# Token tile 3's sum over states: scaled on ScalarE, added by accumulating DMAs

### What is the reference?

```python
# scan block: N = 16 states
proj = x @ x_proj_w.T + x_proj_b
dt_r, Bm, C = split(proj, [64, 80])
dt = softplus(dt_r @ dt_proj_w.T + dt_proj_b)
dA = exp(dt x A);  dBX = (dt * x) x Bm          # [b, l, d, n]
h[l] = dA[l] * h[l-1] + dBX[l]                  # along the tokens
y = einsum('bldn,bln->bld', h, C)               # sum over the 16 states

x = x + 0.5 * ffn(layernorm(x))   # ffn: sigmoid(xr @ W_r.T) * (relu(xk @ W_k.T)**2 @ W_v.T)
x = x + scan_block(layernorm(x))
x = x + 0.5 * ffn(layernorm(x))
```

### What does the change do?

The sum over states of token tile 3 leaves VectorE. ScalarE multiplies the turned tile by C into `scaled_h` (two buffers), five phases after the scan, and GpSimd issues a DMA that adds this tile to `xs`; each such DMA waits until the one of the state before has landed. A small GpSimd instruction stands ahead of each. Smaller edits: the row loads of B go one state at a time; `dt_r` and `bc_t` become one tile `proj`, written by one ScalarE instruction instead of two; the gate product is written in place in `gate`; two pieces of the timetable and the slots of some statistics move.

```diff
-ORDER = (some("K1", 0, 3) + some("R1", 0, 0, 1, 2, 3)
-         + some("T2", 2, 0) + some("V1", 0, 0) + some("T2", 2, 1) + some("V1", 0, 1) + some("T2", 2, 2)
+ORDER = (some("K1", 0, 2, 3) + some("R1", 0, 0, 1, 2, 3)
+         + some("V1", 0, 0) + some("T2", 2, 0) + some("V1", 0, 1) + some("T2", 2, 1) + some("T2", 2, 2)
...
-         + some("K1", -1, 0, 1, 2))
+         + some("K1", -1, 0, 1))
...
-STATS_SLOT = 6
+STATS_SLOT = 7
+SCALE_LATER = 5
+TILE = TT - 1
...
+    for n in range(N):
+        give_pool(PHASES + TT * n + TILE + SCALE_LATER + 1, "Y", n)
...
-                    for group in range(2, N // BG):
-                        sp.wait_ge(dbx_ready, count(it, dbx_ready, N * (it.i - 1) + BG * (group - 1)))
-                        load_b(it.i - 1, group)
+                    for n in range(2, 12):
+                        sp.wait_ge(dbx_ready, count(it, dbx_ready, N * (it.i - 1) + n - 1))
+                        load_b(it.i - 1, n)
...
+            def add_column(it, j, n):      # GpSimd
+                if n == 0:
+                    pool.wait_ge(normed[2], count(it, normed[2], TT * (j + 1)))
+                else:
+                    pool.wait_ge(*column_landed(it, j, n - 1))
+                pool.wait_ge(*tile_read(it, j, n * TT + TILE))
+                pool.tensor_tensor(paced[:, n], ones[:], ones[:], ALU.mult)
+                pool.dma_start(xs[:, j % RING, TILE], scaled_h[:, n % 2], accum_op=ALU.add).then_inc(
+                    column_added[n % 2], 16)
...
+            def scale_column(it, j, unit):      # ScalarE
+                m, t = unit // TT, unit % TT
+                if m == 0:
+                    act.wait_ge(*read_through(it, j, "C", 0))
+                if m >= 2 or j > 0:
+                    act.wait_ge(*column_landed(it, *((j, m - 2) if m >= 2 else (j - 1, N + m - 2))))
+                act.wait_ge(h_turned, count(it, h_turned, N * TT * j + unit + 1))
+                act.activation(scaled_h[:, m % 2], h_tok[:, unit % 2], ACT.Copy,
+                               scale=bc_tok[:, j % 2, t, N + m:N + m + 1]).then_inc(scaled, 1)
...
-                    if phase >= SUM_LATER and it.has(1):
-                        sum_column(it, it.i - 1, phase - SUM_LATER)
-                    if phase < SUM_LATER and it.has(2):
-                        sum_column(it, it.i - 2, phase - SUM_LATER + PHASES)
+                    unit = (phase - SUM_LATER) % PHASES
+                    lag = 1 if phase >= SUM_LATER else 2
+                    if it.has(lag) and not on_scalar(unit):
+                        sum_column(it, it.i - lag, unit)
```

More of the change, by code:

```diff
@@ L36 @@
 RING = 4
-BG = 2
 PER_BATCH = 4
@@ L43, with on_scalar, vector_units @@
 PHASES = 4 * N
+SCALE_LATER = 5
+TILE = TT - 1
+SCALED = N
+def on_scalar(unit):
+    return unit % TT == TILE
+def vector_units(unit):
+    return sum(not on_scalar(u) for u in range(unit))
 def some(piece, lag, *ks):
     return [(piece, k, lag) for k in ks]
-ORDER = (some("K1", 0, 3) + some("R1", 0, 0, 1, 2, 3)
-         + some("T2", 2, 0) + some("V1", 0, 0) + some("T2", 2, 1) + some("V1", 0, 1) + some("T2", 2, 2)
+ORDER = (some("K1", 0, 2, 3) + some("R1", 0, 0, 1, 2, 3)
+         + some("V1", 0, 0) + some("T2", 2, 0) + some("V1", 0, 1) + some("T2", 2, 1) + some("T2", 2, 2)
          + some("V1", 0, 2) + some("T2", 2, 3) + some("V1", 0, 3)
@@ L61 @@
          + some("T1", -1, 2) + some("V2", 2, 2) + some("T1", -1, 3) + some("V2", 2, 3)
-         + some("K1", -1, 0, 1, 2))
+         + some("K1", -1, 0, 1))
 PE_COST = {"T": 0.8, "Z": 0.5, "C": 0.3, "V": 0.25}
 PE_STEPS = {"T": 1, "Z": 1, "K": DG, "R": DG, "V": 3 * DG, "P": DG, "C": 1, "D": 1}
-ACT_STEPS = {"T": 2, "Z": 1, "K": 3, "R": 1, "V": 0, "P": 2, "C": 1, "D": 2}
+ACT_STEPS = {"T": 2, "Z": 1, "K": 3, "R": 1, "V": 0, "P": 1, "C": 1, "D": 2}
 LATER = dict(T=0, Z=1, K=1, R=1, V=0, P=1, C=0, D=0, mix=1)
 LOGARITHMS = 4
-STATS_SLOT = 6
+STATS_SLOT = 7
 KIND = {"1": 0, "2": 1, "Z": 2}
@@ L125, in timetable @@
             read_at[p, k] = give_pool(at, "A" + p[1], k)
-    for kind, at in (("2", 2 * PHASES + SUM_LATER), ("Z", read_at["V1", TT - 1] + 1), ("1", -PHASES + 4 * STATS_SLOT)):
+    for n in range(N):
+        give_pool(PHASES + TT * n + TILE + SCALE_LATER + 1, "Y", n)
+    for kind, at in (("2", 2 * PHASES + SUM_LATER + 3), ("Z", read_at["V1", TT - 1] + 1), ("1", -PHASES + 4 * STATS_SLOT)):
         for s in range(2 * TT + 1 if kind == "1" else TT + 1):
@@ L212, in macaron_kernel @@
         w_x = sb("w_x", [P, DG, PROJ])
-        w_dt = sb("w_dt", [RANK + 1, D])
+        w_dt = sb("w_dt", [PROJ + 1, D])
         b_x = sb("b_x", [PROJ, 1])
@@ L232, in macaron_kernel @@
         gate = sb("gate", [P, TT, D])
-        gated = sb("gated", [P, 2, D])
         z_t = sb("z_t", [P, DG, T])
-        dt_r = sb("dt_r", [RANK + 1, T])
-        bc_t = sb("bc_t", [2 * N, T])
+        proj = sb("proj", [PROJ + 1, T])
         bc_tok = sb("bc_tok", [P, 2, TT, 2 * N])
@@ L239, in macaron_kernel @@
         u = sb("u", [P, DG, T])
-        b_all = sb("b_all", [P, 2, BG, T])
+        b_all = sb("b_all", [P, 3, T])
         dbx = sb("dbx", [P, 2, DG, T])
@@ L244, in macaron_kernel @@
         state = sb("state", [P, N, DG])
+        scaled_h = sb("scaled_h", [P, 2, D])
+        paced = sb("paced", [P, N, DG])
         stats = sb("stats", [P, 3, TT, 6])
@@ L265, in macaron_kernel @@
         scratch_in = sem("scratch_in", 32)
-        b_in = [sem(f"b_in{b}", 16 * N // BG // 2) for b in range(2)]
+        b_in = [sem(f"b_in{b}", 16 * uses) for b, uses in enumerate((N // 2 - 1, N // 2, 1))]
         filled = sem("filled", fills_per_chunk)
@@ L289, in macaron_kernel @@
         h_turned = sem("h_turned", N * TT)
-        summed = sem("summed", N * TT)
+        summed = sem("summed", N * TT - SCALED)
+        scaled = sem("scaled", SCALED)
+        column_added = [sem(f"column_added{b}", 16 * N // 2) for b in range(2)]
         def count(it, semaphore, value):
@@ L318, in read_through, with summed_through, tile_read, b_place @@
             return done[b], count(it, done[b], fills[j, piece, k] // RING + 1)
+        def summed_through(it, j, unit):
+            return summed, count(it, summed, (N * TT - SCALED) * j + vector_units(unit + 1))
+        def tile_read(it, j, unit):
+            if on_scalar(unit):
+                return scaled, count(it, scaled, SCALED * j + unit // TT + 1)
+            return summed_through(it, j, unit)
+        def b_place(n):
+            return n % 2 if n else 2
+        def column_landed(it, j, n):
+            return column_added[n % 2], count(it, column_added[n % 2], 16 * (N // 2 * j + n // 2 + 1))
         def transposed_before(it, phase):
@@ L346, in _, with load_b @@
                              (neg_a[:], a_log), (w_k[:], wk_t), (w_r[:], wr_t), (w_v_raw, wv_t), (w_x[:], xp_t),
-                             (w_dt[0:RANK, :], dt_t), (w_dt[RANK:RANK + 1, :], dt_b)):
+                             (w_dt[0:RANK, :], dt_t), (w_dt[PROJ:PROJ + 1, :], dt_b)):
                 sp.dma_start(dst, src).then_inc(weights_in, 16)
[L350 to L354, removed]
+            def load_b(j, n):
+                row = scratch[j % 2, n:n + 1, :].broadcast_to([P, T])
+                sp.dma_start(b_all[:, b_place(n)], row).then_inc(b_in[b_place(n)], 16)
             def dram_chunk(tensor, it, j):
@@ L378, in body @@
                     sp.wait_ge(*read_through(it, j, "P", 0))
[L379 to L383, removed]
+                    sp.dma_start(scratch[j % 2, 0:N // 2], proj[RANK:RANK + N // 2, :]).then_inc(scratch_in, 16)
+                    sp.dma_start(scratch[j % 2, N // 2:N], proj[RANK + N // 2:RANK + N, :]).then_inc(scratch_in, 16)
+                if it.has(1):
+                    for n in range(12, N):
+                        sp.wait_ge(dbx_ready, count(it, dbx_ready, N * (it.i - 1) + n - 1))
+                        load_b(it.i - 1, n)
+                if it.has(0):
                     sp.wait_ge(scratch_in, count(it, scratch_in, 32 * (j + 1)))
@@ L430, in add @@
                 pool.wait_ge(*read_through(it, j, "V" + which, t))
-                pool.tensor_tensor(xs[:, j % RING, t], xs[:, j % RING, t], gated[:, t % 2], ALU.add).then_inc(
+                pool.tensor_tensor(xs[:, j % RING, t], xs[:, j % RING, t], gate[:, t], ALU.add).then_inc(
                     x_added, 1)
@@ L468, in drive @@
                     pool.wait_ge(u_ready, count(it, u_ready, DG * (j + 1)))
[L469 to L472, removed]
+                landed = b_in[b_place(n)]
+                uses, before = (1, 0) if n == 0 else (N // 2, n // 2) if n % 2 else (N // 2 - 1, n // 2 - 1)
+                pool.wait_ge(landed, count(it, landed, 16 * (uses * j + before + 1)))
+                b_n = b_all[:, b_place(n)].unsqueeze(1).broadcast_to([P, DG, T])
                 pool.tensor_tensor(dbx[:, n % 2], u[:], b_n, ALU.mult).then_inc(dbx_ready, 1)
+            def add_column(it, j, n):
[7 more added lines that the diff above has]
```

(49 more changed lines are left out.)

### Where does the old version spend its time?

The page is one execution under the profiler, slowest core; times in us unless marked ns, Lnnn a source line. Parts: engine busy times, 40 slices in busy tenths (PEclk is TensorE's granted clock), DMA queues, the critical chain, the costliest instruction groups (busy, mean ns, idle before and its releaser), DMA issues. The chain is left out here.

```text
span 4668.5 us, 62952 instructions
## 1 busy us (share of the span) xinstructions
PE 4039.4 (87%) x17664; PEld 2495.9 (53%) x17664; DVE 4407.6 (94%) x5441; ACT 3148.8 (67%) x5475; POOL 3515.3 (75%) x2188
## 2 busy tenths in 40 slices
PE   5788988988998889988888888988988988988967
PEld 2455555545555555555555555555555555555544
DVE  0899999999999999999999999999999999999995
ACT  4666777766777666767666777666777666777652
POOL 2777887777887777877787877777877777877773
PEclk9799999999999999999999999999999999999978
DMA  1011111111110111110111110111110111110110
GB/s 64 31 41 46 51 51 34 45 50 47 51 51 30 49 46 50 51 51 28 50 47 50 51 46 33 50 46 51 51 46 33 51 47 51 51 47 32 41 41 23
DMA packets 73417, 210.50 MB, mean 45 GB/s; under 512 B 6274, under 2 KB 6530, under 8 KB 72643
## 3 DMA queue, kind: packets, MB, share of 16 engines
q1 hardware_dynamic: 73026, 205.98, 12.7%
HBM read 171.35 MB, written 34.60 MB: 44 GB/s over the span
## 5 line engine op out<-in xcount | busy, mean ns | idle before, releaser
L473 POOL TENSOR_TENSOR dbx<-u,b_all 128x2048 f32<-128x2048 f32 x512 | 2333.9, 4558 | 1.4 <-issue 1.2
L510 ACT ACTIVATE dec<-dt,neg_a 128x512 f32<-128x512 f32 x2048 | 1414.1, 691 | 1201.3 <-DVE h L670 1160.2
L670 DVE TENSOR_TENSOR_SCAN h<-dec,state,dbx 128x512 f32<-128x512 f32 x1536 | 1955.6, 1273 | 25.8 <-POOL state L457 15.2
L768 PEld LDWEIGHTS h_tok<-eye,h 128*128 128x128 f32 x8192 | 1013.5, 144 | 1387.5 <-issue 1104.7
L768 PE MATMUL h_tok<-eye,h 128*128 128x128 f32 x8192 | 1294.3, 282 | 452.2 <-DVE h L670 365.3
L686 DVE SCALAR_TENSOR_TENSOR xs<-h_tok,bc_tok,xs 128x512 f32<-128x512 f32 x2048 | 1491.5, 728 | 53.8 <-PE h_tok L768 52.8
L818 PE MATMUL ring<-mixed,w_k 128*128 128x512 f32 x2048 | 1008.5, 607 | 39.4 <-DVE mixed L717 39.4
L818 PE MATMUL ring<-w_r,mixed 128*128 128x512 f32 x2048 | 995.0, 595 | 0.0
L670 DVE TENSOR_TENSOR_SCAN h<-dec,dbx 128x512 f32<-128x512 f32 x512 | 620.8, 1213 | 14.3 <-ACT dec L510 14.3
L431 POOL TENSOR_TENSOR xs<-xs,gated 128x512 f32<-128x512 f32 x256 | 327.3, 1284 | 331.7 <-DVE gated L731 328.2
L818 PEld LDWEIGHTS ring<-mixed,w_k 128*128 128x128 f32 x2048 | 354.5, 197 | 264.4 <-issue 252.1
(11 more groups left out here) (60 smaller groups left out, 3206.8 us busy)
## 6 DMA issues: line engine op xcount, KB each, us to landing
b_all<-scratch_b SPq DMA_DIRECT2D x256, 512.0 KB, 3.6
xs<-in_x SPq DMA_DIRECT2D x32, 1024.0 KB, 5.4
out_y<-xs SPq DMA_DIRECT2D x32, 1024.0 KB, 5.2
w_k<-in_wk_t SPq DMA_DIRECT2D x1, 1024.0 KB
w_r<-in_wr_t SPq DMA_DIRECT2D x1, 1024.0 KB
h<-in_wv_t SPq DMA_DIRECT2D x1, 1024.0 KB
scratch_b<-bc_t SPq DMA_DIRECT2D x64, 16.0 KB
w_x<-in_xp_t SPq DMA_DIRECT2D x1, 192.0 KB
```

The lines of the kernel that those rows point to most:

```text
L473: pool.tensor_tensor(dbx[:, n % 2], u[:], b_n, ALU.mult).then_inc(dbx_ready, 1)
L510: act.activation(dec[:, unit % 2], dt[:, j % 2, g], ACT.Exp, scale=neg_a[:, g, n:n + 1]).then_inc(dec_ready, 1)
L670: dve.tensor_tensor_scan(h[:, n % 2, g], dec[:, unit % 2], dbx[:, n % 2, g], 0.0 if j % PER_BATCH == 0 else state[:, n, g:g + 1], ALU.mult ...
L768: ins = pe.transpose(h_tok[:, unit % 2, g * P:(g + 1) * P], h[:, m % 2, g, t * P:(t + 1) * P], eye[:])
```

### How long did it take before?

| | before |
|---|---|
| median time | 4668.8 us |
| profiled execution, its own time | 4670.36 us |
| its span | 4668.5 us |
| VectorE busy | 4407.6 us (94%), 5441 instructions |
| TensorE matmul busy | 4039.4 us (87%), 17664 |
| GpSimd busy | 3515.3 us (75%), 2188 |
| ScalarE busy | 3148.8 us (67%), 5475 |
| busy in the stretch from 2300 to 2450 us | VectorE 148.66, TensorE 135.43, GpSimd 119.91, ScalarE 110.03 of 150 us |
| granted TensorE clock, mean | 0.964 |
| VectorE's longest idle sums: for mixed from ScalarE, for V banks from TensorE, for turned tiles | 80.5, 77.5, 52.8 us |

### What did the forecast say?

The prediction took VectorE to bound the kernel: 4669 us less 328 us of moved sums gives 4341 us, and about 100 us for late dbx gives 4440 us, with a range from 4360 to 4610 us.

### Did it help?

Change in run time: +4.9%.

The changed kernel takes 4898.8 us (median of 4 runs, 4896.6 to 4899.4), the kernel before 4670.0 us beside it. The ratio is 1.0489, with a 95% interval from 1.0471 to 1.0507: the change costs 229 us.

A forecast was written before the change was run, and what follows sets the result against it.

The forecast's parts named there:

- 512 x 0.64 = 328 us leave the bounding engine: VectorE's sums: 512 of 2048 go, each freeing 0.64 us, so 328 us less and 4669 - 328 = 4341 us.
- There dbx comes late: GpSimd's slots with four step sizes or driving terms: dbx late 1.5 us twice a chunk, about 100 us over 32 chunks.
- its bounds of 0.33 to 1.28 us: GpSimd's DMA issue: 0.33 us (a SyncE queue record) to 1.28 us (a 128x512 addition), 170 to 660 us for 512.
- the 3785 to 4275 us of the forecast: GpSimd's total with 512 small instructions (some 100 us) and 512 issues: just below VectorE on the mean.
- The chain of accumulating DMAs: DMAs adding tile 3 to xs: each link has a whole state's time and should hide, so no time was added.
- The tile that ScalarE reads late: Token tile 3 on ScalarE: it holds one of two PSUM buffers and costs a few us more here and there.
- The rival: GpSimd's DMA issue holds it for 2 us or more, giving 4750 us; chance of a slower kernel 0.13.

### Why was the prediction wrong?

The forecast was 4440 us with a range from 4360 to 4610 us, 229 us faster than before. It came out 229 us slower, at 4899 us.

**The main cause.** The DMAs that add the tile cost far more than they were put at, by way of GpSimd's in-order list. With the timetable of the kernel before, the product on ScalarE with nothing added took 4540 us and the whole change 4857 us: small instructions, DMAs and the waits for their landing cost 317 us there, against some 100 us in the forecast. Each state costs GpSimd 0.75 us more (0.61 for the issue of the accumulating DMA, 0.14 for the small instruction ahead of it). VectorE's waits say where this arrives: 143 us more for dbx, the driving term that GpSimd makes for each state's scans, and 186 us for the last landing of a chunk, which is late in part because the issue stands behind other work in the same list (7.5 us in the chunk that was looked at). With the new timetable the DMAs cost 141 us (4758 to 4899 us).

Taken one after the other, the parts add up to the result: the smaller edits without the timetable -10 us, the product on ScalarE -120, small instructions and DMAs +317, the new timetable +42, together +229 us. The forecast had -328 and +100. In another order the parts have other sizes, as the figures for the new timetable show.

**The timetable was put at nothing.** The forecast had no term for the moved order of pieces and statistics. Alone, with all four sums on VectorE and no DMA, the new timetable takes 4793 us against 4660 us with the old one. VectorE then waits 122 us for dbx instead of 9, 3.6 to 3.8 us at the start of a chunk, and GpSimd waits longer for gates, logarithms and rows of B. In the whole change it costs 42 us net, since it shortens the landing's wait from 186 to 64 us.

**"So 512 x 0.64 = 328 us leave the bounding engine, and with nothing else in the way the kernel takes 4341 us."** Most of the work did leave: VectorE's busy time fell by 272 us in the changed kernel and by 298 us with the product alone and the old timetable. But even there, with no DMA and no new timetable, only 120 us arrived. The step failed because a mean was taken for the whole period. VectorE's 148.7 busy us of 150 hid that other engines were as full in parts of each chunk: in the kernel before, TensorE and ScalarE were both busy for all 8.87 us from 2014.25 to 2023.12, and GpSimd 24.76 of the 25 us from 2350. Once VectorE had less to do, it waited for turned tiles (39 us more), decays (50), dbx (35) and without a releaser in the profile (41), in pieces of 0.4 to 1.4 us on the mean. What would remove these waits isn't settled. In the full change, cutting ScalarE's product to an eighth of its columns gave 39 us back, and cutting part of TensorE's matmuls 55 us.

**"There dbx comes late, an estimated 1.5 us twice a chunk, or about 100 us."** The place and the mechanism were right, and the issue of 0.61 us lay inside its bounds of 0.33 to 1.28 us. The 4034 us of GpSimd's busy time count drawn-out records; worked out from starts it is an estimated 3515 + 384 = 3899 us, inside the 3785 to 4275 us of the forecast. The size was nearly right for the DMAs alone: they lengthen the wait for dbx by 73 us with the new timetable and by 143 us, small instructions included, with the old one. It was wrong for the whole: VectorE waited 248 us for dbx in the changed kernel, 6.5 us at the turn of a chunk in the timeline. The estimate took two slots one by one and knew nothing of the timetable's 122 us. Four step sizes, three additions, four driving terms u, two dbx and two issues stand there in one unbroken stretch of 25 us. Taking about 4 us a chunk out of that stretch, by cutting u, made the kernel 114 us faster.

**"The chain of accumulating DMAs has a whole state's time for each link and should hide."** Right for the links: GpSimd waited 9.7 us in all for the landing ahead. Wrong for the end of the chain, where VectorE's statistics of the second norm need the last addition. The forecast put this at nothing, and it measured 64 us, and 186 us with the old timetable.

**"The tile that ScalarE reads late … costs a few us more here and there."** Too small: waits for decays grew by 101 us and for turned tiles by 51 us in the whole change. With the product alone and the old timetable they grew by 50 and 39 us. The product's duration accounts for a part of it only, as cutting it gave 39 us. TensorE's mean granted clock fell too, from 0.964 to 0.951; with the product alone it was 0.964, so the 178 us lost there are not the clock's, and what the fall costs in the whole change was not run.

**The rival** named for a slower kernel was an issue that holds GpSimd for 2 us or more. It took 0.61 us and the kernel was slower all the same. The rival had the right engine, GpSimd, but with an issue over three times too long and without the last landing.

### What carries over to other kernels?

Before moving work off the busiest engine, look at each stretch of its period for the engine that is next in line; here 298 us of VectorE's work were worth 120 us even when nothing was added to GpSimd. A DMA that GpSimd issues isn't free because its transfer hides: count its issue in GpSimd's in-order list over the longest unbroken stretch between two things that the busiest engine waits for, and count the landing of the last DMA of a chain, from the time at which the list gets to its issue. A timetable tuned around one wait is a change of its own and should be timed alone.

### What did the runs show of the hardware?

An accumulating DMA of 256 KB from SBUF to SBUF holds GpSimd for 0.61 us from its start to that of the next instruction, with a record of 1.12 us on the mean. The records behind it are drawn out by some 0.3 us for each such DMA since GpSimd last idled: dbx is printed with about 4.5, 4.8, 5.1 or 5.4 us, while its successor starts a median 4.50 us after it. It landed after a median 3.8 us (3.2 to 7.1). The Trainium skill, "DMA: Bandwidth & Descriptors", section "Anatomy of one DMA — SWDGE (gpsimd) path", fits a DMA issued by GpSimd as about 2.0 us plus the bytes divided by 436e3. By that, 256 KB would be an estimated 2.6 us; the page's fit doesn't speak of accumulation, the trace has 3.8 us, and the measurement decides.

The 134 MB that these DMAs moved did not slow GpSimd's dbx: its successor starts 4.51 us after it with them (2024.88 to 2029.39) and 4.50 us without (1934.13 to 1938.63 in the kernel before), and the median is 4.50 us in both traces.
